# Three stages of a fused two-block transformer kernel rearranged: first feed-forward, the passage between the blocks, last feed-forward

### What is the reference?

```python
x = x + attn_a(layernorm(x))      # 16 heads of 8, causal, no bias
x = x + ffn(layernorm(x))
x = x + attn_b(layernorm(x))      # 16 heads of 8, not causal, gamma/beta, biases bqk, bv, bproj
x = x + ffn(layernorm(x))

def ffn(x):                       # x: [batch, 256, 128]
    gf = sigmoid(gelu(gelu(mean(x, tokens) @ g1 + b) @ g2 + b) @ g3 + b)
    out = x
    for _ in range(3):
        tf = sigmoid(gelu(gelu(gelu(out @ w1 + b) @ w2 + b) @ w3 + b) @ w4 + b)   # 128, 64, 32, 1
        coupling = 0.1 + ar * (0.7 * gf + 0.3 * tf - 0.5) * 2.0                    # one number a token
        out = out + coupling * twist(out)         # twist: the four quarters exchanged, with signs
    return out
```

### What was edited?

In the first feed-forward VectorE copies the turned state of batch 0 (`copy_turned`) and ScalarE reads it again only for the sum over tokens; the first layer waits for VectorE's copy. The offset of batch 0 and the sum X + N are made on GpSimd, and the state of batch 0 is advanced by `first_cycle` and `second_cycle` in place of `two_cycles` and `combine`. `turn_o` of batch 1 moves behind the third gate layer.

Between the blocks the first q and k are made in two pieces with the third layer of batch 1 between them; coupling and next state of its second cycle move ahead of the masked copies of k on VectorE. Q and k of group 2 are made before the first exponentials and in place of a point between them. The bias of v is added by a matmul of the identity with `bv` for batch 2, so that ScalarE can copy v in place of VectorE. ScalarE also makes `xnT` of batch 3 and two scalings by alpha that GpSimd had.

In the last feed-forward the ops of batch 1 stand before those of batch 0 on all engines from the first cycle on. `w0` of batch 0 is copied by ScalarE, the offsets are made by GpSimd, and half of `layer1_tokens(0)` moves behind the fourth layer.

```diff
--- before.py
+++ after.py
@@ -321,7 +321,9 @@
         pe.wait_ge(S["xtr"], B + 1)
...
             last = pe.matmul(TAIL[:, t * P:(t + 1) * P], xnT[:, B % NB, t * P:(t + 1) * P], S["w" + phase(B)]["wv"],
-                             start=True, stop=True)
+                             start=True, stop=B != NB)
+            if B == NB:
+                last = pe.matmul(TAIL[:, t * P:(t + 1) * P], ident, S["wb"]["bv"], start=False, stop=True)
         last.then_inc(S["vg"], 1)
...
     def make_qk(B, g, banks=(GEN, GEN)):
...
@@ -344,7 +346,7 @@
                 pe.wait_ge(S["xlr"], B + 1)
...
-    def make_qk_from_parts(B, g, banks):
+    def make_qk_of_high(B, g, banks):
...
         wh, wl = S["wqkh" + phase(B)], S["wqkl" + phase(B)]
...
@@ -357,12 +359,16 @@
             pe.wait_ge(S["low_" + phase(B)], 2 - n)
...
+    def make_qk_of_low(B, g, banks):
+        pe, b, wh = nc.tensor, B % NB, S["wqkh" + phase(B)]
         pe.wait_ge(S["xlr"], B + 1)
...
@@ -486,6 +492,13 @@
             act.activation(xh[:, B % NB, :], bank[:, 0:T], ACT.Identity, bias=S["wb"]["beta"],
...
+    def copy_xnT(B):
+        act = nc.scalar
+        act.activation(xnT[:, B % NB, :], TAIL[:, 0:T], ACT.Identity, bias=S["wb"]["beta"],
+                       scale=S["wb"]["gamma"]).then_inc(S["xtr"], 1)
...
         for n in which:
...
@@ -564,7 +577,8 @@
             dve.tensor_copy(xnT[:, b, :], bank[:, 0:T]).then_inc(S["xtr"], 1)
...
             dve.wait_ge(S["xhr"], B + 1)
-            dve.tensor_scalar(xnT[:, b, :], bank[:, 0:T], S["wb"]["gamma"], S["wb"]["beta"], ALU.mult, ALU.add).then_inc(S["xtr"], 1)
+            if B == NB:
+                dve.tensor_scalar(xnT[:, b, :], bank[:, 0:T], S["wb"]["gamma"], S["wb"]["beta"], ALU.mult, ALU.add).then_inc(S["xtr"], 1)
             dve.wait_ge(S["xtr"], B + 1)
...
@@ -737,6 +751,7 @@
     counts = S.setdefault("dve_step_counts", [0] * NB)
...
     coupled = {}
+    w_on_scalar, offset_on_pool = {(0, 1): 1, (1, 0): 2}, ((0, 0), (1, 0), (1, 1))
...
@@ -759,7 +774,10 @@
                 pe.wait_ge(S["f_ready"], 1)
...
             pe.wait_ge(S["ex"], HG * UNITS * (p + 1))
-        after(pe, copied, b, 1, 1)
+        if p == 0 and b == 0:
+            pe.wait_ge(S["turned_copied"], 1)
+        else:
+            after(pe, copied, b, 1, 1)
         pe.matmul(U0[b], f["w1"], nT[:, b, :], start=True, stop=True).then_inc(h1m[b], 1)
...
     def layer1_tokens(b, tiles=(0, 1)):
...
@@ -820,6 +838,18 @@
...
+    def copy_turned(b):
+        dve = nc.vector
+        after(dve, turned, b, 1, 1)
+        dve.tensor_copy(nT[:, b, :], TU[b]).then_inc(S["turned_copied"], 1)
+    def sum_turned(b):
+        act = nc.scalar
+        act.wait_ge(S["turned_copied"], 1)
+        act.activation(h1[:, 1 - b, :], TU[b], ACT.Identity, accum_out=sums[:, b:b + 1]).then_inc(copied[b], 1)
...
         after(act, turned, b, 1, 1)
...
@@ -897,8 +927,8 @@
...
         all_done(b)
-        if k == 0 and p == 0 and b == 1:
-            dve.wait_ge(S["w_copied"], 1)
+        if k == 0 and (p, b) in w_on_scalar:
+            dve.wait_ge(S["w_copied"], w_on_scalar[p, b])
         for t in range(2):
...
             dve.scalar_tensor_tensor(u[:, b, k, t, :], w_old[:, b, t, :], ct[:, b, k, t:t + 1], u_old,
...
@@ -917,6 +947,8 @@
...
         dve = nc.vector
+        if k == 0 and (p, b) in offset_on_pool:
+            after(dve, offr, b, 1, 1)
         after(dve, tta, b, k + 1, 3)
...
         coupled[b, k] = counts[b]
...
@@ -947,13 +979,22 @@
...
+        turned_state(b, t)
+        other_state(b, t)
+    def turned_state(b, t):
         dve, n = nc.vector, 2 * b + t
-        c, mc = ct[:, b, 0, t:t + 1], minus_c[:, b, t:t + 1]
         if t == 0:
             after(dve, twisted, b, 1, 1)
-            dve.wait_ge(added[b], 1)
         all_done(b)
-        dve.scalar_tensor_tensor(tw[:, n, :], N[:, n, :], mc, tN[:, n, :], ALU.mult, ALU.add)
+        dve.scalar_tensor_tensor(tw[:, n, :], N[:, n, :], minus_c[:, b, t:t + 1], tN[:, n, :], ALU.mult, ALU.add)
+    def other_state(b, t):
+        dve, n, c = nc.vector, 2 * b + t, ct[:, b, 0, t:t + 1]
+        if t == 0:
+            dve.wait_ge(added[b], p + 1 if b == 0 else 1)
         dve.scalar_tensor_tensor(N[:, n, :], tN[:, n, :], c, N[:, n, :], ALU.mult, ALU.add)
...
@@ -998,6 +1040,13 @@
             last = pool.tensor_scalar(dst[:, :, to * q:(to + 1) * q], src[:, :, from_ * q:(from_ + 1) * q], sign, None, ALU.mult)
...
+    def offset_pool(b):
+        pool = nc.gpsimd
+        after(pool, gact, b, 3, 3)
+        pool.tensor_scalar(off[:, b:b + 1], gate[:, b:b + 1], S["ar7"][:], 0.1, ALU.mult, ALU.add).then_inc(offr[b], 1)
...
         pool.wait_ge(S["normed"], NB * p + b + 1)
...
@@ -1015,19 +1064,33 @@
     def pool_all_done():
...
-    def two_cycles_pool(b):
+    def scaled_state(b):
+        act = nc.scalar
+        act.wait_ge(S["pool_step"], 2)
+        for n in (2 * b, 2 * b + 1):
+            act.activation(tw[:, n, :], tN[:, n, :], ACT.Copy, scale=alpha[:, b, n % 2:n % 2 + 1])
+            last = act.activation(base[:, n, :], N[:, n, :], ACT.Copy, scale=alpha[:, b, n % 2:n % 2 + 1])
+        last.then_inc(S["state_scaled"], 1)
+    def coefficients_pool(b):
...
         c0, c1 = ct[:, b, 0, :], ct[:, b, 1, :]
-        n, tn, t, s = N[:, rows[b], :], tN[:, rows[b], :], tw[:, rows[b], :], base[:, rows[b], :]
         q.wait_ge(dstep[b], coupled[b, 1])
...
+    def two_cycles_pool(b):
+        q = nc.gpsimd
+        n, tn, t, s = N[:, rows[b], :], tN[:, rows[b], :], tw[:, rows[b], :], base[:, rows[b], :]
+        q.wait_ge(S["state_scaled"], 1)
         pool_all_done()
-        q.tensor_tensor(t, tn, each(alpha[:, b, :]), ALU.mult)
-        q.tensor_tensor(s, n, each(alpha[:, b, :]), ALU.mult)
         pool_done(q.tensor_tensor(n, n, each(beta[:, b, :]), ALU.mult))
...
         q.tensor_tensor(t, t, n, ALU.subtract)
...
@@ -1202,16 +1266,17 @@
         def first_unit(B):
...
             att.scores(B, 0, 0)
-            att.make_qk(B, 2)
+            att.scores_for_max(B, 1, 3)
             att.scores(B, 0, 1)
...
             att.scores(B, 0, 2)
+            att.scores(B, 0, 3)
+            busy(6, 1)
             att.turn_max(B, 1)
-            busy(6, 2)
+            busy(6, 1)
+            att.scores_for_max(B, 2, 0)
             att.make_qk(B, 3)
-            att.scores(B, 0, 3)
-            busy(6, 2)
-            att.scores_for_max(B, 2, 0)
+            busy(6, 1)
             att.scores_for_max(B, 2, 1)
...
         def second_unit_b():
...
@@ -1249,21 +1314,21 @@
...
             ff.layer1(0)
+            ff.layer1_tokens(0, (0,))
             ff.gate_layer(0, 0)
             att.times_v(B, G - 1)
-            ff.layer1_tokens(0, (0,))
             ff.layer2(0, 0)
             ff.gate_layer(0, 1)
-            att.turn_o(B)
+            ff.layer1_tokens(0, (1,))
             ff.layer3(0, 0)
             ff.gate_layer(0, 2)
-            ff.layer1_tokens(0, (1,))
+            att.turn_o(B)
             ff.layer4(0, 0)
+            busy(0, 1)
             att.turn_y(B)
             busy(0, 1)
+            ff.turn_u(0, 1)
             att.project(B)
-            ff.turn_u(0, 1)
-            busy(0, 2)
             ff.layer2(0, 1)
...
             ff.layer3(0, 1)
...
@@ -1278,8 +1343,8 @@
             ff.layer2(1, 0)
...
             ff.gate_layer(1, 1)
+            ff.layer4(0, 2)
             ff.layer3(1, 0)
-            ff.layer4(0, 2)
             ff.gate_layer(1, 2)
...
             ff.layer4(1, 0)
...
@@ -1294,43 +1359,44 @@
             att.turn_o(B)
...
             ff.gate_layer(0, 1)
-            ff.layer1_tokens(0)
+            ff.layer1_tokens(0, (0,))
             att.turn_y(B)
...
             ff.layer4(0, 0)
-            busy(0, 8)
+            ff.layer1_tokens(0, (1,))
+            busy(0, 5)
             ff.turn_u(0, 1)
...
             busy(0, 1)
+            ff.layer1(1)
             ff.gate_layer(1, 0)
-            ff.layer1(1)
+            ff.layer3(0, 1)
+            ff.layer2(1, 0)
             ff.layer1_tokens(1, (0,))
-            ff.layer3(0, 1)
             ff.gate_layer(1, 1)
-            ff.layer2(1, 0)
+            ff.layer3(1, 0)
             ff.gate_layer(1, 2)
+            ff.layer1_tokens(1, (1,))
+            ff.layer4(1, 0)
             ff.layer4(0, 1)
-            ff.layer3(1, 0)
-            ff.layer1_tokens(1, (1,))
+            busy(0, 3)
+            ff.turn_u(1, 1)
+            busy(0, 2)
+            ff.layer2(1, 1)
+            ff.turn_u(0, 2)
             busy(0, 1)
-            ff.layer4(1, 0)
-            ff.turn_u(0, 2)
-            busy(0, 2)
+            ff.layer3(1, 1)
             ff.layer2(0, 2)
             busy(0, 1)
-            ff.turn_u(1, 1)
+            ff.layer4(1, 1)
             ff.layer3(0, 2)
-            ff.layer2(1, 1)
+            busy(0, 1)
             ff.layer4(0, 2)
-            busy(0, 1)
-            ff.layer3(1, 1)
             busy(0, 2)
-            ff.layer4(1, 1)
-            busy(0, 4)
```

(137 more changed lines are left out.)

### What does the profiler show before the change?

How to read it: one execution, slowest core, us unless ns; L and a number is a source line. 1 busy time by engine, 2 the same in 40 slices (tenths; PEclk the granted TensorE clock), 3 DMA queues, 4 the chain that set the end, 5 groups by cost and what they waited for, 6 DMA issues and landing times. The chain is left out here.

```text
span 146.5 us, 2676 instructions; the slowest of 8 cores (145.5 to 146.5 us)
## 1 busy us (share of the span) xinstructions
PE 129.8 (89%) x916; PEld 80.6 (55%) x916; DVE 108.2 (74%) x293; ACT 92.9 (63%) x222; POOL 55.2 (38%) x103
## 2 busy tenths in 40 slices
PE   6669997999989989989898978999999899999990
PEld 2136665667755645446464655657675556455430
DVE  4769969666866635788689979889997604787792
ACT  7147196777876784365376777779795795165530
POOL 7324046467662790231008853034370250150000
PEclk9999999999999999999999999999999999999997
DMA  3650000000000000000000000000000000000011
GB/s 50 190 188 0 0 4 0 0 2 9 0 0 0 0 4 0 0 0 4 0 0 0 2 0 0 4 0 0 2 4 0 0 0 4 0 0 0 2 36 36
DMA packets 1821, 1.99 MB, mean 14 GB/s; under 512 B 144, under 2 KB 1424, under 8 KB 1808
## 3 DMA queue, kind: packets, MB, share of 16 engines
q1 hardware_dynamic: 1808, 1.83, 4.3%
HBM read 1.57 MB, written 0.26 MB: 12 GB/s over the span
## 5 line engine op out<-in xcount | busy, mean ns | idle before, releaser
L525 ACT ACTIVATE probs<-ps 128x384 f32<-128x384 f32 (+1 forms) x64 | 32.9, 541 | 13.8 <-PE ps L421 6.8
L600 DVE TENSOR_REDUCE mw<-ps 128x2 f32<-128x512 f32 (+1 forms) x56 | 36.3, 687 | 6.4 <-PE ps L396 3.4
L679 POOL TENSOR_TENSOR km<-qk,const_in 96x512 fp32r<-96x512 f32 (+1 forms) x14 | 17.5, 1250 | 33.1 <-DVE qk L581 21.9
L231 PE MATMUL ps<-zeros_h 128*128 128x512 bf16 x92 | 27.7, 402 | 1.4 <-POOL zeros_h L159 1.4
L392 PE MATMUL ps<-km,qk 96*128 96x512 f32 x56 | 23.4, 458 | 0.8 <-DVE mw L600 0.3
L265 POOL TENSOR_TENSOR rstd<-veps,minus_half 128x2 f32<-128x2 f32 x8 | 5.7, 713 | 29.8 <-DVE veps L260 29.6
L443 PE MATMUL ps<-probs,vx 128*32 128x256 f32 (+1 forms) x256 | 15.5, 358 | 0.0
L688 POOL TENSOR_SCALAR_AFFINE_SELECT probs<-probs 128x256 f32<-128x256 f32 x30 | 11.4, 406 | 5.8 <-ACT probs L525 5.8
L424 PE MATMUL ps<-qk,km 128*128 128x256 f32 x64 | 12.6, 302 | 0.7 <-ACT probs L525 0.7
L231 PEld LDWEIGHTS ps<-zeros_h 128*128 128x128 bf16 x92 | 8.0, 103 | 9.1 <-issue 4.3
L392 PEld LDWEIGHTS ps<-km,qk 96*128 96x128 f32 x56 | 10.4, 191 | 4.2 <-issue 2.7
(11 more groups left out here) (157 smaller groups left out, 252.3 us busy)
## 6 DMA issues: line engine op xcount, KB each, us to landing
wf_in<-weights_f SPq DMA_DIRECT2D x1, 436.0 KB, 6.7
wb_in<-weights_b SPq DMA_DIRECT2D x1, 389.0 KB, 7.1
X<-x_in SPq DMA_DIRECT2D x2, 128.0 KB, 4.2
wa_in<-weights_a SPq DMA_DIRECT2D x1, 256.0 KB, 5.6
y_out<-X SPq DMA_DIRECT2D x2, 128.0 KB, 1.8
causal_in<-causal SPq DMA_DIRECT2D x1, 128.0 KB, 5.4
const_in<-const SPq DMA_DIRECT2D x1, 66.5 KB, 3.5
```

Source lines behind the costliest of these rows:

```text
L231: nc.tensor.matmul(S["ps"][0:rows, bank, :], S["zeros_h"][:, 0:rows], S["zeros_h"][:], start=True, stop=True)
L525: act.activation(probs[:, u % 2, i, 0:cols], ST[i % 2][:, 0:cols], ACT.Exp, scale=scale).then_inc(S["ex"], 1)
L600: dve.reduce_max(mw[:, u % 2, t, :].rearrange("p (i e) -> p i e", e=DH)[:, heads, 0], MX[n % 3][:, 0:cols].rearrange("p (i k) -> p i k", k ...
L679: pool.tensor_tensor(km[0:SL, g, 0:n, :], qk[0:SL, g, 1, :].bitcast(F32).unsqueeze(1).broadcast_to([SL, n, T]), S["const"]["head_rows"][0: ...
```

### How long did it take before?

| what | value |
|---|---|
| time, median of 3 runs | 148.17 us (147.87 to 149.32) |
| the profiled execution: its time | 148.24 us |
| its span, slowest core (all cores 145.5 to 146.5) | 146.5 us |
| granted TensorE clock, mean of each core | 0.993 to 1.000 |
| busy over the span: TensorE matmul | 129.8 us, 89% |
| VectorE | 108.2 us, 74% |
| ScalarE | 92.9 us, 63% |
| GpSimd | 55.2 us, 38% |
| VectorE, 78 to 84 us / 84 to 90 us of the span | 5.82 / 4.74 of 6 us |
| ScalarE, the same stretches | 4.43 / 4.95 of 6 us |
| VectorE, 96 to 106 us | 9.08 of 10 us |
| TensorE and VectorE, 136 to 144 us | 6.56 and 6.52 of 8 us |

### What was expected?

Three serial stretches were taken as the bound, the last feed-forward setting the end and VectorE leading between the blocks. Gains of 1.1 + 0.6 + 1.0 + 0.2 = 2.9 us, taken as 2.6, gave 145.6 us (144.0 to 147.6).

### Faster or slower?

Run time stayed within half a per cent, up by 0.49%.

| | before | after |
|---|---|---|
| time, median of 20 runs each, same chip | 147.91 us (147.66 to 149.61) | 148.81 us (148.26 to 150.74) |
| ratio to the kernel before | | 1.0049 [1.0027, 1.0071] |
| the profiled execution: its time, its span | 148.24, 146.5 us | 149.15, 147.4 us |
| TensorE busy, matmuls of zeros recorded | 129.8 us, 92 | 131.1 us, 77 |
| VectorE / ScalarE / GpSimd busy | 108.2 / 92.9 / 55.2 us | 107.8 / 95.3 / 55.6 us |

The account below looks back on a forecast made before the run.

Parts of the forecast that it names:

- Last feed-forward with batch 1 first on all engines: Last feed-forward: batch 1's first cycle falls from 5.87 to about 5.0 us, its second from 4.68 to 4.4; 1.1 us less.
- Ahead of it: Before the last feed-forward: half of the 1.06 us token layer leaves the path, an offset and a copy leave VectorE; 0.6 us.
- Between the blocks: VectorE loses the 0.48 us v copy, a similar xnT pass and a 0.90 us wait for TensorE; 1.0 us net.
- First feed-forward: First feed-forward: the earlier first layer brings nothing by itself; moving the token layer off the fourth layer brings about 0.2 us.
- The rival for a slower kernel: ScalarE overloaded between the blocks starts block b's attention about 2.5 us later: 149.8 us; chance of slower by over 1%: 0.06.

### Why was the prediction wrong?

The prediction was 145.6 us (144.0 to 147.6), 2.6 us less; measured were 148.81 us beside 147.91, a ratio of 1.0049 [1.0027, 1.0071]. It missed twice: three of its four gains were sized too large, and one term, the clock, was not in it at all. With the clock kept the change gains about 0.3 us; so about 2.3 us of the miss are gains that did not come, and about 1 us is the clock.

**The main cause of the slower kernel is TensorE's clock.** The rearrangement leaves TensorE idle for longer in the first feed-forward and between the blocks: 1.10 us in 60 to 66 us of the span against 0.47 in the kernel before, and 0.82 us in 72 to 78 against 0.57. Part of what had filled this time were matmuls of zeros, which compute nothing and only keep TensorE busy. Behind the gaps the granted clock drops from 2.4 to 1.2 GHz for about 3.4 us (estimated from the mean clocks of the windows), on some of the cores: in every run on at least one, on 3.4 of 8 on average (counted by a mean clock of 0.988 or less). Such a core, called fallen here, loses 1.03 us in the first feed-forward or 1.59 us between the blocks, and the slowest core is the time. These experiments show that this is the cause:
- With seven matmuls of zeros put back in these stretches, and nothing else changed, no core fell in 10 runs, and the kernel took 147.33 us beside 147.56 of the kernel before, a ratio of 0.9982 [0.9972, 0.9993]. Against the 1.0049 of the change as it was, measured on another chip, that is 0.67%, 1.0 us of 148.
- With nothing but four matmuls of zeros taken out of the kernel before, it took 151.49 us beside 147.92 (ratio 1.0211 [1.0134, 1.0287]), and one core stood at the lower clock for about 10 us, while the cores that kept the clock were no later than before.
- The last feed-forward's part alone, which let no core fall, took 147.08 us (ratio 0.9970); the first feed-forward's part alone 149.41 (1.0121) and the part between the blocks alone 149.04 (1.0095), with a fallen core in all four runs of the one and in seven of eight of the other. The eighth, without one, took 147.70 us. These ran on the same chip as the kernel with the seven matmuls, so cores fall on that chip as well.

The Trainium skill (TensorE: Matmul & The Clock Gate, "What's actually happening") says that the clock follows how busy TensorE has been of late, between a state of 1.2 and one of 2.4 GHz; the trace agrees, with 1.00 ahead of the falls and 0.50 behind them. It also shows cores with the same idle time (1.10 us in 60 to 66) of which one fell and one did not. I had read the kernel's granted clock of 0.993 to 1.000 as given, and not as something that the matmuls of zeros upheld and a new order could lose.

**The gains, at the full clock**, sum to 0.32 us and not to 2.9; the earliest cores end at 145.2 us instead of 145.5.
- Last feed-forward with batch 1 first on all engines, whose first cycle was to shrink from 5.87 to 5.0 us and whose second from 4.68 to 4.4, forecast −1.1 us: measured 0 (15.62 us from batch 1's norm to the last coupling, before and after). The first cycle took 5.61 us, the second 4.65. What was left out is its own token layer, two times 0.70 us of matmuls ahead of the fourth layer, whoever goes first: the fourth layer's input was ready at 131.36 us, and it started at 131.88 behind the second of them. The third cycle, which had run at 4.41 us undisturbed, took 4.70, because batch 0's fourth layer and two matmuls of zeros now stood ahead of its turn on TensorE. Going first moved part of the disturbance from the first cycle to the last. Both causes are read from the timeline; with this stage changed alone the stretch took the same 15.62 us, and no run took the token layer out.
- Ahead of it, where half of a token layer, an offset and a copy were to leave the path, forecast −0.6: measured −0.44. Mechanism right: half of the token layer left the path (0.63 us in the chain of waits instead of 1.06), which gives most of it.
- Between the blocks, where the v copy, a pass of xnT (the turned, scaled input) and a wait for TensorE were to leave VectorE, forecast −1.0: measured +0.50. This is the step that failed furthest. The v copy did leave VectorE, and a maximum that had waited 0.90 us for TensorE no longer waits. Of that wait 0.70 us came off the path (from the end of the variance to the norm 0.81 us in place of 1.51): the norm has to wait for 0.70 us of GpSimd's square root anyway. The pass of xnT did not stand in this stage but behind the norm of batch 1, in block b, which takes 28.09 us against 28.07, so leaving it out gained nothing. And the new order put the low parts ahead of the maxima's subtraction, which starts a 1.46 us masked copy on GpSimd beside it: the subtraction took 0.83 instead of 0.19 us, with 0.45 us of unexplained idle on VectorE soon behind it. With the low parts put back behind the update, it took 0.19 us again and the stage 17.96 us instead of 18.75 (before the change 18.24); so the order on VectorE did cost 0.79 us here, more than the whole excess of 0.50, though block b then took 0.30 us more. Only 0.28 of the forecast 1.0 us would have come even so. That kernel nevertheless took 148.29 us (ratio 1.0018 [0.9988, 1.0048]), as TensorE then idled 1.63 of 2 us at another place and cores fell.
- First feed-forward, forecast −0.2: measured −0.40, better than forecast. This stage and the next cannot be judged apart: the part of this stage alone gave it back, as the passage into block b then took 0.68 us more, while with the part between the blocks alone that passage took 18.39 us and not 18.74. Part of the +0.50 there may be this gain given back; the two parts together gave +0.10.
- The rival for a slower kernel, a ScalarE overloaded between the blocks that starts block b late, with 149.8 us: not what happened. ScalarE's table load starts at 77.91 us, 1.5 us earlier than on the same core before (79.39), its v copy takes 0.43 us, and block b takes 28.09 us against 28.07. The kernel did get slower, but for another reason.

What stays open: which of the gaps brings the clock down (the seven matmuls were put back together, not one by one), why some cores fall in a run and others with the same gaps do not, why the kernel before, too, lost one core's clock in 3 of 13 runs on one chip and in none of 21 on another, and what the 0.45 us of idle without a releaser are: with the part between the blocks alone, and the same subtraction of 0.83 us, they were 0.10.

### What carries over to other kernels?

Where a kernel holds TensorE's clock up with matmuls of zeros, each of them belongs to the order around it: after every change of order, even one that shortens the schedule, look first at the granted clock of each core, then at what TensorE did ahead of a fall, and refill the gaps before judging the order. One core at the full clock proves nothing, as its neighbour with the same gaps may fall. A program for several cores takes the time of its unluckiest core, so a fall that 3.4 cores of 8 see on average was paid here in all 20 runs. Fillers are not always free: four of them cost 0.22 us at the full clock, and saved far more. When work is put first in a shared pipeline, count its own steps again, and ask which later cycle receives what it displaced.

### What did the runs show of the hardware?

- A granted clock can fall on some cores of a chip and not on others that run the same program: in one execution three cores fell at 66 to 70 us of the span, two at 78 to 82, and three not at all.
- The clock can fall behind small gaps, and need not. TensorE was busy for 1.29, 1.91 and 1.70 us of three stretches of 2 us ahead of the fall, its longest wait 0.71 us; two other cores with the same busy times kept the clock. With 2.00, 1.91 and 2.00 and the same other work none fell in 10 runs.
- The price varies between 1.03 us and 4.1 us for one fall: with four matmuls of zeros fewer, one core stayed at the lower level for about 10 us (estimated from the mean clocks of its windows).
- A 128x8 subtraction on VectorE took 0.83 us beside a 96x768 masked copy of 1.46 us on GpSimd, ending 0.05 us behind it, and 0.19 us where that copy came later.
